# Attention beside a recurrence: half of the queries keep their scores queries by keys and are turned later

### What does this kernel compute?

```python
x = layernorm(x_in, g1, beta1); c = layernorm(ctx, g1, beta1)
q, k, v = heads(x, Wq, bq), heads(c, Wk, bk), heads(c, Wv, bv)
attn = softmax(q @ k.T / sqrt(32))                 # 256 x 256 for each of 8 heads
x1 = x_in + (attn @ v) @ W_o.T + b_o
U = (layernorm(x1, g2, beta2) @ W_in.T + b_in) @ Bmat
for t in range(256):                               # one after the other
    s = silu(s @ A.T) + U[:, t]
    states[t] = s
out = x1 + states @ Cmat + mean_t(program_probs) @ W_prog.T + b_prog
```

### Which lines change?

Each batch row's queries are split. For queries 0-127 ("near") all is as before, in one piece over both groups of heads. For queries 128-255 ("far") the scores are made once, queries by keys; VectorE takes the maxima, ScalarE the exponentials with the maximum as its bias, and they stay queries by keys. They are turned by TensorE in 64 steps of the recurrence, and VectorE copies them into the places the value product reads. The way of its own of batch 3 is gone. The scale goes into the queries. The value bias is added to the turned attention output, which drops a product with `woT`; the program mean and its rows move into the recurrence. All lists of order are new.

```diff
-            def exponentials(s, g, u):
-                act.wait_ge(logit_psum[u], 2 * (2 * s + g) + 2)
-                act.activation(probs_exp[s][:, NJ * g + 2 * u:NJ * g + 2 * u + 2].rearrange("p j c t -> p (j c) t"),
-                               unit_of("logits", s, g, u)[:], ACT.Exp, scale=SCALE).then_inc(exp_done, 1)
...
+            def exponentials(b, u):
+
+                act.wait_ge(logit_psum[u], 2 * nth("logits", b))
+                act.activation(probs_exp[:, b, 2 * NG * u:2 * NG * u + 2 * NG, :, 0:P].rearrange("p s c t -> p (s c) t"),
+                               unit_of("logits", b, u)[:].rearrange("p s (c t) -> p (s c) t", t=P),
+                               ACT.Exp).then_inc(near_exp[u], 1)
+
+            def far_exponentials(b, u):
+
+                act.wait_ge(far_max[u], nth("far", b))
+                for i in range(2 * NG):
+                    s = 2 * NG * u + i
+                    last = act.activation(probs_exp[:, b, s, :, P:T], unit_of("far", b, u)[:, i].rearrange("p (c t) -> p c t", t=P),
+                                          ACT.Exp, bias=neg_far[:, b, s:s + 1])
+                last.then_inc(far_exp[u], 1)
...
+            far_exponentials(2, 0)
+            far_exponentials(2, 1)
+            far_exponentials(3, 1)
+            far_exponentials(3, 0)
+
+            act.activation(table_seed[:, 0:1], table_seed[:, 1:2], ACT.Silu)
...
             def keep_turned(k):
-                dve.wait_ge(laterT_psum, NJ * k)
-                dve.tensor_copy(oT[:], turn_bank).then_inc(laterT_done, 1)
...
+                dve.wait_ge(laterT_psum, NJ * (k + 1))
+                dve.tensor_tensor(oT[:], turn_bank, bv.unsqueeze(2).broadcast_to([P, NG, P]), ALU.add).then_inc(laterT_done, 1)
...
+            def keep_far(n):
+
+                half, h = divmod(n, NH)
+                at = (0, P + S)[half]
+                dve.wait_ge(far_turned, B * NJ * (n + 1))
+                dve.tensor_copy(probs_exp[:, :, slot(h), :, at:at + S], far_bank[n % 2]).then_inc(far_done, 1)
...
+            far_maximum(2, 0)
+            far_maximum(2, 1)
+            divide_first()
+            far_maximum(3, 1)
+            keep_turned(0)
+            far_maximum(3, 0)
+            row_sums(0)
...
-            def scores(s, g):
...
+            def scores(what, b):
+
+                pe.wait_ge(k_done[b], 1)
+                pe.wait_ge(q_done[b], 1)
+                take_units(what, b)
+                first, done = {"near": (0, near_psum), "far": (P, far_psum)}[what]
                 for g in range(NG):
                     for j in range(NJ):
...
+                        prod = pe.matmul(unit_of(what, b, j // 2)[:, NG * (j % 2) + g],
+                                         qT[b][head_rows(j), g, first:first + P], kT[b][head_rows(j), g],
+                                         start=True, stop=True, tile_position=(HD * j, 0))
...
+            def far_pair(t):
+
+                n = far_steps.index(t)
+                half, h, b = n // (NH * B), n // B % NH, n % B
+                if n == 0:
+                    pe.wait_ge(later_o_done, 1)
+                if b == 0:
+                    wait(pe, far_done, n // B - 1)
+                for c in range(NC):
+                    for i in range(NJ):
+                        prod = pe.matmul(far_bank[n // B % 2][HD * i:HD * i + HD, b, c],
+                                         probs_exp[:, b, slot(h), c, P + HD * i:P + HD * i + HD], ident[:, S * half:S * half + S],
+                                         start=True, stop=True, tile_position=(0, HD * i))
+                        if c == NC - 1:
+                            prod.then_inc(far_turned, 1)
...
+            def values_beside(t, k, parts):
                 for n in parts:
                     half_head(k, n)
-                keep_clock_tiled(192 if len(parts) < 2 else 160)
...
+                if t in far_steps:
+                    far_pair(t)
+                else:
+                    keep_clock_tiled(192 if len(parts) < 2 else 160)
```

More of the change, by code:

```diff
@@ L90, in xattn_seq_kernel @@
         v_aug = sb("v_aug", [P, B, NC, NH, HV])
[L91 to L97, removed]
+        neg_max = sb("neg_max", [P, B, NG, P])
+        neg_maxT = sb("neg_maxT", [P, B, NG, P], F32R)
+        neg_far = sb("neg_far", [P, B, NH])
+        probs_exp = sb("probs_exp", [P, B, NH, NC, T])
         resid = sb("resid", [P, NK, H])
@@ L223, in xattn_seq_kernel @@
[L223 to L227, removed]
+        pairs = [("far", 0), ("near", 0), ("near", 1), ("logits", 0), ("logits", 1), ("far", 1), ("near", 2), ("near", 3),
+                 ("logits", 2), ("logits", 3), ("far", 2), ("far", 3)]
@@ new lines, in nth, with unit_number, unit_of, unit_read @@
+        def nth(what, b):
+            return 1 + [n for w, n in pairs if w == what].index(b)
+        def unit_number(what, b, u):
+            return 2 * pairs.index((what, b)) + u
+        def unit_of(what, b, u):
+            return unit[unit_number(what, b, u) % NS]
+        def unit_read(what, b, u):
+            return {"near": near_max, "far": far_exp, "logits": near_exp}[what][u], nth(what, b)
+        def slot(h):
+            return NG * (h % NJ) + h // NJ
+        singles = [("context", 0, 0), ("x", 0, 1), ("keys", 0, 0), ("queries", 0, 1), ("context", 1, 0), ("x", 1, 1),
+                   ("keys", 1, 0), ("queries", 1, 1), ("context", 2, 0), ("x", 2, 1), ("keys", 2, 0), ("turned", 0, 0),
+                   ("queries", 2, 1), ("turned", 1, 0), ("context", 3, 1), ("x", 3, 0), ("keys", 3, 1), ("queries", 3, 0),
+                   ("values", 3, 1), ("values", 0, 0), ("turned", 2, 1), ("values", 1, 0), ("turned", 3, 1), ("setup", 0, 0),
+                   ("first values", 0, 0), ("values", 2, 1), ("first turned", 0, 1)]
@@ L229, in bank_number @@
         def bank_number(what, n):
[L231 to L233 removed]
+            return [m for w, i, m in singles if (w, i) == (what, n)][0]
         def bank_of(what, n):
@@ L396, in first_exponentials @@
[L396 to L400, removed]
-                last.then_inc(first_exp, 1)
-            def keep_first():
-                act.wait_ge(firstT_psum, 1)
-                act.activation(first_probs[:].rearrange("p g c t -> p (g c) t"),
-                               bank_of("firstT", B - 1)[:].rearrange("p a (c t) -> p (a c) t", t=P), ACT.Identity)\
-                    .then_inc(firstT_done, 1)
+                    last = act.activation(wu[:, k], nat[:, k], ACT.Identity, scale=g2[:, k:k + 1])
@@ L428, in _ @@
-            exponentials(1, 0, 0)
-            keys(3)
-            exponentials(1, 0, 1)
-            queries(3)
-            exponentials(1, 1, 0)
-            exponentials(1, 1, 1)
-            keep_values(3)
-            setup_input()
-            first_exponentials()
-            exponentials(2, 0, 0)
-            exponentials(2, 0, 1)
-            keep_first()
-            exponentials(2, 1, 0)
-            exponentials(2, 1, 1)
-            turn_first()
-            keep_maxima(3, 0)
-            for g in range(NG):
-                for u in range(2):
-                    exponentials(3, g, u)
+            context(1)
@@ new lines, in _ @@
+            states(1)
+            far_exponentials(0, 0)
+            keys(1)
+            queries(1)
+            context(2)
+            far_exponentials(0, 1)
+            keys(2)
+            queries(2)
+            exponentials(0, 0)
+            context(3)
+            exponentials(0, 1)
+            exponentials(1, 0)
+            exponentials(1, 1)
+            keys(3)
+            far_exponentials(1, 0)
+            queries(3)
+            far_exponentials(1, 1)
+            keep_values(3)
@@ new lines, in keys, with queries @@
+            def keys(b):
+                dve.wait_ge(k_psum, b + 1)
+                for g in range(NG):
+                    last = dve.tensor_scalar(kT[b][:, g], bank_of("keys", b)[:, g], bk[:, g:g + 1], None, ALU.add)
+                last.then_inc(k_done[b], 1)
+            def queries(b):
+                dve.wait_ge(q_psum, b + 1)
+                for g in range(NG):
+                    last = dve.tensor_scalar(qT[b][:, g], bank_of("queries", b)[:, g], bq[:, g:g + 1], SCALE,
+                                             ALU.add, ALU.mult)
+                last.then_inc(q_done[b], 1)
@@ new lines, in keep_values, with setup_input @@
+            def keep_values(b):
+                dve.wait_ge(v_psum[b], 1)
+                for c in range(NC):
+                    last = dve.tensor_copy(v_aug[:, b, c, :, 0:HD],
+                                           bank_of("values", b)[:, c].rearrange("p (h d) -> p h d", d=HD))
+                last.then_inc(v_done[b], 1)
+            def setup_input():
+                dve.wait_ge(wu_psum, 1)
+                nat = bank_of("setup", 0)[:, 0, 0:NG * S].rearrange("p (k s) -> p k s", k=NG)
+                dve.tensor_copy(wu_raw[:], nat)
```

(200 more changed lines are left out.)

512 lines of the change are left out of this document (208 added, 304 removed).

### Where does the old version spend its time?

One profiled execution on the slowest core, in us unless ns is written; L12 is line 12 of the kernel. 1 busy time (PEld: TensorE's weight loads), 2 busy tenths in 40 slices (PEclk: granted clock), 3 DMA queues, 4 the chain that ended last, 5 costly groups with the idle time before them and its releaser, 6 DMA issues.

```text
span 207.7 us, 8209 instructions; the slowest of 8 cores (204.0 to 207.7 us)
## 1 busy us (share of the span) xinstructions
PE 196.7 (95%) x3746; PEld 123.1 (59%) x3746; DVE 66.8 (32%) x179; ACT 79.6 (38%) x319; POOL 36.3 (17%) x45
## 2 busy tenths in 40 slices
PE   7599999999999889999999999999999999999992
PEld 7477778777777556566566556546547546343231
DVE  1665954542519512324224123114113112200000
ACT  2033387656561653333333333333333333333330
POOL 2239976000008200200201101100100200200000
PEclk9969999999999999999999999999999999999997
DMA  5999400000000000000001000000000001000000
GB/s 111 291 269 233 119 0 0 3 0 5 0 3 3 3 3 3 3 3 28 3 3 28 3 5 28 3 3 28 3 5 28 6 0 32 0 3 27 3 0 25
DMA packets 5682, 6.85 MB, mean 33 GB/s; under 512 B 464, under 2 KB 5136, under 8 KB 5648
## 3 DMA queue, kind: packets, MB, share of 16 engines
q1 hardware_dynamic: 5232, 5.81, 10.4%
q10 hardware_dynamic: 416, 0.52, 1.1%
HBM read 5.28 MB, written 1.05 MB: 30 GB/s over the span
## 4 chain that ended last, share of the span: by engine, by line
PE 90%; DMA 3%; DVE 3%; ACT 2%; issue 1%; DVEq 0%; ACTq 0%
PE unit L859 33%; PE unit L1073 12%; PE bank L808 6%; PE bank L682 4%; PE bank L872 4%; PE unit L896 4%; PE unit L733 4%; PE unit L714 4%; PE bank L692 4%; PE bank L700 4%; DMA c_in<-in_ctx 3%; PE unit L907 2%; PE bank L665 2%; PE bank L852 2%; PE bank L802 1%
## 5 line engine op out<-in xcount | busy, mean ns | idle before, releaser
L859 PE MATMUL unit<-packed 128*32 128x192 f32 (+3 forms) x510 | 111.5, 313 | 0.0
L451 ACT ACTIVATE yu<-unit 64x4 f32<-64x4 f32 x255 | 43.5, 170 | 84.8 <-PE unit L1073 84.8
L1073 PEld LDWEIGHTS unit<-yu,packed 128*32 128x32 f32 x1020 | 36.8, 108 | 58.9 <-ACT yu L451 50.2
L1073 PE MATMUL unit<-yu,packed 128*32 128x4 f32 x1020 | 59.2, 183 | 0.6 <-DVE yu L612 0.6
L859 PEld LDWEIGHTS unit<-packed 128*32 128x32 f32 x510 | 42.6, 110 | 0.0
L808 PE MATMUL bank<-v_aug,probs_exp 128*32 128x33 f32 x896 | 31.6, 202 | 0.0
L322 POOL TENSOR_TENSOR rstd<-rstd,minus_half 128x1 f32<-128x1 f32 x8 | 4.4, 552 | 97.7 <-DVE rstd L602 97.7
L487 DVE TENSOR_REDUCE neg_max<-unit 128x4 f32<-128x1024 f32 x16 | 19.0, 1221 | 3.5 <-PE unit L714 3.5
L808 PEld LDWEIGHTS bank<-v_aug,probs_exp 128*32 128x32 f32 x896 | 19.7, 110 | 0.4 <-issue 0.4
L376 ACT ACTIVATE probs_exp<-unit 128x1024 f32<-128x1024 f32 x16 | 15.8, 1022 | 4.8 <-PE unit L737 4.8
L896 PE MATMUL unit<-packed,oT 128*32 128x128 f32 x224 | 12.3, 281 | 0.0
(11 more groups left out here) (115 smaller groups left out, 202.0 us busy)
## 6 DMA issues: line engine op xcount, KB each, us to landing
c_in<-in_ctx SPq DMA_DIRECT2D x4, 256.0 KB, 8.6
resid<-in_x SPq DMA_DIRECT2D x4, 256.0 KB, 9.5
out<-out_sb SPq DMA_DIRECT2D x8, 128.0 KB
x_in<-in_x SPq DMA_DIRECT2D x3, 256.0 KB, 8.8
packed<-in_pack SPq DMA_DIRECT2D x1, 736.0 KB, 10.7
wkv<-in_wkvT SPq DMA_DIRECT2D x1, 512.0 KB, 8.3
x_in<-in_x ACTq DMA_DIRECT2D x1, 256.0 KB, 6.3
wq<-in_wqT ACTq DMA_DIRECT2D x1, 256.0 KB, 7.4
```

The lines of the kernel that those rows point to most:

```text
L451: act.activation(yu[0:S, t // TO, :, t % TO], z_bank, ACT.Silu).then_inc(y_ready, 1)
L859: pe.matmul(clock_bank[:, 0:columns], aT2[:, 0:HD], woT[:, 0, 0:columns], start=True, stop=True, tile_position=(0, P - HD))
L1073: z = pe.matmul(z_bank[HD * i:HD * i + HD], aT2[:, HD * i:HD * i + HD], yu[:, (t - 1) // TO, :, (t - 1) % TO], start=True, stop=True, tile ...
```

### What were the times without the change?

| | |
|---|---|
| time, median of 3 runs | 210.91 us (210.46 to 211.81) |
| profiled execution: span of the slowest core | 207.7 us (cores 204.0 to 207.7) |
| TensorE busy, matmul / weight load | 196.7 / 123.1 us |
| ScalarE / VectorE / GpSimd busy | 79.6 / 66.8 / 36.3 us |
| 16 exponentials of 128x1024 on ScalarE | 15.8 us, 1022 ns each |
| 16 maxima over 128x1024 on VectorE | 19.0 us, 1221 ns each |
| ScalarE idle before the 255 SiLU, until TensorE's product | 84.8 us |
| mean granted TensorE clock of that core | 0.987 |

### What did the forecast say?

TensorE was taken to bound the front, and the loop TensorE, ScalarE, TensorE the recurrence. With 10.8 us leaving the front, 3.5 given back and nothing for the recurrence, 210.9 - 7.3 = 203.6 us, range 199.5 to 208.0.

### Did it help?

The kernel now needs 4.5% more time.

The changed kernel takes 220.11 us (median of 4, 219.32 to 220.87) against 210.69 us: ratio 1.045, 95% interval 1.0401 to 1.0499. It is 9.4 us slower.

A forecast was written before the change was run, and what follows sets the result against it.

The forecast's parts named there:

- The turning in the recurrence: In 64 recurrence steps, eight products of 64 columns, mostly replacing a clock-keeping product, fit into the interval: counted as nothing.
- The strongest way to the other side: In the recurrence, turning products delay 64 steps by 0.15 us each, 9.6 us: 213.2 us; slower by over 1% given 0.11.
- The front, in which the scores are made, bound by TensorE: Before the recurrence, TensorE is busy at nine tenths or more for nearly all the stretch up to about 62 us.
- the work forecast to leave it: In TensorE's front, turned products, maxima turns, value bias and program rows, and batch 3's special path leave: together 10.8 us.
- the 5.3 forecast: In the front, turned products made for half of the queries only: about 5.3 us of 10.6 us go.
- The turns of maxima: In the front, half of the sixteen turns go, at 0.44 us for two: 1.8 us saved.
- The front's net gain: Before the recurrence: 10.8 us leave TensorE, 3.5 us are given back, so the recurrence starts about 7.3 us earlier.
- the 3.5 us given back: In the front: PSUM rounds held longer, batch 3 perhaps not normalised in time, far maxima before the first normalisation: 3.5 us.

### Why was the prediction wrong?

The main cause: the changed kernel puts more instructions into TensorE's stream during the recurrence than are supplied to it. The turning of the far exponentials takes 8 fp32 products per step in 64 steps, 32 instructions where a clock-keeping product had 4. Steps 9 to 121 hold 4,908 instructions in place of 3,011, the instructions come in packets of 256 at one per 3.55 us or so, and TensorE pauses in mid-stream where a block of 256 instructions ends and the next is not there yet. The 107 pauses of more than 0.38 us on the eight cores lie 256 instructions or a multiple of it apart (less at most three), and each ends 2.2 to 2.9 us after a packet began. With the turning made by wider products, 16 or 24 instructions fewer in each of the 64 steps, no such pause was left. The recurrence grew from 127.5 to 139.8 us. Added alone to the kernel before, with their results unread, such products made its recurrence 11.8 us longer (221.64 against 210.46 us for the kernel); as many products of half the instructions made it 2.0 us longer (212.57 us); with the turning and its copies left out, the changed kernel took 207.51 us.

**The turning in the recurrence, eight products beside each of 64 steps, "should fit into the interval, so I count nothing for it": wrong, and it turned the sign.** The step that failed is this one: the term put at nothing measured 12.3 us. Its reasoning about the single step held: in the changed kernel nearly all steps with a turning take 0.50 us, as all did before. The count it left out is that of instructions over several steps. The trace of before gave a hint: an fp32 product stands in it as two matmul records, and its page counts 29 packets, 0.48 MB, of instructions; their spacing, 4.5 us and more in that stretch, could have been asked of the trace.

**The strongest way to the other side (the turning and its weight loads make each of the 64 steps 0.15 us later, 9.6 us in all, 213.2 us): the right place, the wrong mechanism.** The products do cost about 12 us, but in few long pauses, and not in their own steps. The mechanism named is real for wider weights: with the turning made by products of 64 columns of weights each such step took 0.63 us, and with 128 columns 0.84 us.

**The front, in which the scores are made, bound by TensorE: mostly right.** It was busy nearly throughout, and the work forecast to leave it did leave. The turned scores of one batch take 1.5 us (31.82 to 33.33) where two groups took 2.6; that is 4.4 us for four batches against the 5.3 forecast, as 128-column products do not take half the time of 256-column ones (0.45 us for eight records against 0.61 to 0.71). The turns of maxima were read as sixteen with 0.44 us for two; the sixteen are records of eight turns of 0.44 us each, and the 1.8 us for half of them comes out the same.

**The front's net gain, 7.3 us: mis-sized; it is 2.9 to 3.0 us.** The changed kernel without the turning was 2.9 us faster than the kernel before, and the recurrence of the changed kernel starts 3.0 us earlier. Three things are seen to take more than the 3.5 us given back; only the first was tried by itself. First, the new lists make the first tile's value products one batch at a time, 2.12 us for 32 of them against 1.21 us with two batches in turn, 1.8 us in all; the prediction did not see it. Made in pairs, they brought the start forward by 1.0 us on a core with an undisturbed front. Second, TensorE waits at the end of the front, on that core 0.98 us for the far exponentials, 0.80 for VectorE's copy of the turned output, and 1.08 for the normalisation; in the kernel before it waited 0.45 us for a maximum and 0.85 for exponentials there. Third, the clock. The profile's windows of the changed kernel's slowest core (TensorE and weight-load busy, VectorE, ScalarE, GpSimd, granted clock, DMA share, GB/s):

```profile
10.00:20.00 10.00, 8.66 (x36) 6.79 (x40) 8.10 (x30) 2.87 (x6) 7.69 (x9) 0.66 0.94 251
...
30.00:40.00 10.00, 9.83 (x143) 7.93 (x142) 4.41 (x7) 6.44 (x10) 6.61 (x4) 1.00 0.01 2
40.00:50.00 10.00, 10.00 (x92) 7.68 (x91) 6.97 (x7) 5.60 (x16) 0.00 (x0) 1.00 0.01 2
...
60.00:65.00 5.00, 3.35 (x70) 2.68 (x67) 3.66 (x6) 3.24 (x9) 0.00 (x0) 0.95 0.01 3
65.00:70.00 5.00, 4.86 (x45) 3.38 (x46) 3.05 (x9) 4.31 (x10) 0.57 (x1) 0.50 0.00 0
```

After 3.35 us of work in 5, the clock was 0.50, that is 1.2 GHz, for the next 5 us, in which the first projection took 2.08 us where another core needed 1.16. That other core worked 4.20 of the first 5 us and 3.20 of the next, and kept 1.00. Five of the eight cores had a lowered clock between 64 and 75 us; in the kernel before none had. On four of the five it fell into the first steps of the recurrence, which took 0.75 us in place of 0.50, about 1 us in all: that is part of the recurrence's 12.3 us and not of its want of instructions. At the start, a new scaling of the query bias stands in front of VectorE's first statistics and waits for a small transfer until 7.32 us on this core; that it makes the low clock there longer (6.8 us, and 3.4 in the kernel before) was not tried by itself.

**The sum.** 210.7 - 3.0 for the front + 12.3 for the recurrence = 220.0, measured 220.1 us. The front gives 4.3 us less than forecast and the turning takes 12.3 us more.

### What carries over to other kernels?

Count TensorE's instructions per microsecond beside its busy time. Here a product of fp32 was four instructions, however few its columns, and a stretch asking for 256 instructions per 4.8 us had no pause, one asking for 256 per 3.6 us had a few, and one asking for 256 per 3 us paused again and again; many small tiled products in a latency-bound loop are what brings it there. Idle time named "issue" in the middle of a group that waits for nothing, at distances of 256 instructions or a multiple and not at equal steps, is the sign. Before replacing small tiles by larger ones to save instructions, see what the larger tile does to a small one that must run beside it.

### What did the runs show of the hardware?

- Instructions reach TensorE in packets of 16,384 bytes; where they were consumed fastest, one came per 3.6 us (12 intervals in 43.7 us), though the packet itself takes only 0.9 to 1.4 us on the DMA engine. TensorE went on 2.2 to 2.9 us after the start of the packet that it lacked, and the next packet began 1.0 to 1.7 us later. Why a packet is not asked for sooner is not shown.
- The pause depends on the place in the instruction stream, 256 records or a multiple from the last (less at most three), and not on the kind of work: it fell into turnings, value products and the recurrent product itself.
- Beside products with 128x32 weights, 4 fp32 products with 128x64 weights made a step of 0.50 us take 0.63 us, and 2 with 128x128 weights made it 0.84 us, although 8 with 128x32 weights and the same moving columns left it at 0.50 us.
- Two batches in turn on different column groups: 32 fp32 products of 33 columns (64 matmul records) in 1.21 us, and one batch after the other 2.12 us.
